# The 400 matmuls of the edge count at fixed addresses instead of in a loop

### What is the reference?

```python
# x [12500, 256]; src, dst [200000] int32, dst sorted
def gat(x):                                   # 2 heads of 128
    Wh = (x @ W_w + W_b).reshape(N, H, D)
    e = leaky_relu(s[src] + t[dst], 0.2)
    ex = exp(e - segment_max(e, src)[src])
    alpha = ex / segment_sum(ex, src)[src]
    agg = segment_sum(alpha[:, :, None] * Wh[dst], src)
    return where(deg > 0, agg, Wh)

def sage(x, W_l, b_l, W_r):
    agg = segment_sum(x[src], dst) / max(deg, 1)[:, None]
    return agg @ W_l + b_l + x @ W_r

x = layernorm(x + gat(x))
x = layernorm(x + sage(relu(sage(x, ...)), ...))
```

### What was edited?

The helper takes the number of the product as a Python integer in place of a register and an offset. The loop of TensorE's program, 23 turns of eight matmuls for each list between a written-out first and last turn, becomes 200 matmuls for each list written out. The products, their order, the operands and the waits are the same.

```diff
             @block.tensor
             def _(pe):
-                def count(q, i, j, first=False, last=False):
-                    ins = pe.matmul(pair_sum[:, q, :], high_hot[:, ds(i * BATCH + j, 1), :, :].rearrange(
-                        "p o h c -> p (o h c)"), low_hot[:, ds(i * BATCH + j, 1), :, :].rearrange(
-                        "p o l c -> p (o l c)"), start=first, stop=last)
+                def count(q, n, first, last):
+                    ins = pe.matmul(pair_sum[:, q, :], high_hot[:, n, :, :].rearrange("p h c -> p (h c)"),
+                                    low_hot[:, n, :, :].rearrange("p l c -> p (l c)"), start=first, stop=last)
                     if last:
                         ins.then_inc(pairs_sum, 1)
 
-                turns_here = EC // (BATCH * BATCH)
+                batches = EC // BATCH
                 for q in range(LISTS):
                     pe.wait_ge(hots, q + 1)
-                    for j in range(BATCH):
-                        count(q, 0, j, first=(j == 0))
-                    with pe.Fori(1, turns_here - 1) as i:
-                        for j in range(BATCH):
-                            count(q, i, j)
-                    for j in range(BATCH):
-                        count(q, turns_here - 1, j, last=(j == BATCH - 1))
+                    for n in range(batches):
+                        count(q, n, first=(n == 0), last=(n == batches - 1))
```

### What does the profiler show before the change?

How to read it: one execution, slowest core, us unless ns; L and a number is a source line. 1 busy time by engine, 2 the same in 40 slices (tenths; PEclk the granted TensorE clock), 3 DMA queues, 4 the chain that set the end, 5 groups by cost and what they waited for, 6 DMA issues and landing times. The chain is left out here.

```text
span 8014.4 us, 141186 instructions
## 1 busy us (share of the span) xinstructions
PE 5744.6 (72%) x26169; PEld 4089.0 (51%) x26170; DVE 5759.5 (72%) x19792; ACT 2456.7 (31%) x8996; POOL 5399.0 (67%) x5466
## 2 busy tenths in 40 slices
PE   4666646999999999996566666666676666666664
PEld 3444424766666666664444444444454444444443
DVE  3889965999999999998455555555545666666666
ACT  0000002999999999993000000000030000000002
POOL 0577753777777777761677777777727777777774
PEclk9555558999999999997777788878797888888887
DMA  0000005333333333337344444444364444444444
GB/s 17 3 3 2 2 11 152 106 106 106 106 106 106 106 106 106 106 98 242 120 118 120 118 118 118 120 118 120 111 214 116 118 118 119 119 118 120 118 120 136
DMA packets 438694, 837.90 MB, mean 105 GB/s; under 512 B 107533, under 2 KB 277649, under 8 KB 438550
## 3 DMA queue, kind: packets, MB, share of 16 engines
q0 software_dynamic: 253440, 658.48, 29.4%
q1 hardware_dynamic: 159585, 152.80, 6.1%
q10 hardware_dynamic: 25591, 25.74, 1.0%
HBM read 741.73 MB, written 94.90 MB: 104 GB/s over the span
## 5 line engine op out<-in xcount | busy, mean ns | idle before, releaser
L1475 POOL DMA_INDIRECT rows_s<-through,wanted_s x3136 | 2971.9, 948 | 992.1 <-issue 933.9
L1988 PE MATMUL part_s<-rows_s,onehot_s 128*128 x6656 | 2194.0, 487 | 1411.0 <-ACTq L1943 1269.1
L1988 PEld LDWEIGHTS part_s<-rows_s,onehot_s 128*128 128x128 f32 x6656 | 1526.5, 240 | 2002.8 <-issue 1746.0
L1475 POOL DMA_INDIRECT rows<-table,wanted x1760 | 1666.4, 947 | 546.2 <-issue 497.7
L2019 DVE SCALAR_TENSOR_TENSOR acc<-part_s,share,acc 128x256 f32 x1664 | 805.6, 484 | 748.5 <-PE part_s L1988 706.0
L2022 DVE TENSOR_TENSOR acc<-acc,part_s 128x257 f32 x1664 | 704.6, 423 | 850.2 <-PE part_s L1988 832.0
L1947 ACT ACTIVATE wanted_s<-row 128x4 int32 x768 | 157.6, 205 | 3753.9 <-DMA rows_s<-through,wanted_s 3147.1
L1610 ACT ACTIVATE weighted<-rows,weighted 128x128 f32<-128x128 f32 x3520 | 1076.1, 389 | 14.2
L1658 PE MATMUL part<-weighted,onehot_g 128*128 128x258 f32 x3520 | 1037.1, 423 | 0.2 <-ACT weighted L1610 0.2
L2006 DVE TENSOR_SCALAR onehot_s<-ramp,spot 128x128 f32<-128x128 f32 x3328 | 1035.7, 312 | 0.0
L784 POOL DMA_INDIRECT list<-moved_w,address_w x416 | 632.1, 1520 | 339.2 <-DVE moved_w L1024 163.9
(11 more groups left out here) (317 smaller groups left out, 6250.1 us busy)
## 6 DMA issues: line engine op xcount, KB each, us to landing
rows_s<-through,wanted_s POOLq DMA_INDIRECT x3136
rows<-table,wanted POOLq DMA_INDIRECT x1760
own<-table SPq DMA_DIRECT2D x14, 896.0 KB, 9.2
x<-total ACTq DMA_DIRECT2D x14, 896.0 KB, 8.5
through<-through_e ACTq DMA_DIRECT2D x14, 896.0 KB, 4.1
own_in_s<-x SPq DMA_DIRECT2D x98, 128.0 KB, 2.8
rest<-own_r_s SPq DMA_DIRECT2D x98, 128.0 KB
rest_m<-rest SPq DMA_DIRECT2D x14, 896.0 KB, 6.9
```

The costliest lines, as they stand in the source:

```text
L1475: pool.indirect_dma_start(out=k.rows[:, at, 0:width], out_offset=None, in_=table[:, :], in_offset=bass.IndirectOffsetOnAxis(ap=k.wanted[:, ...
L1988: pe.matmul(part[:, c, 0:WIDE], onehot[:, j % 4, c, :], k.rows[:, ds(at[c], 1), 0:WIDE], start=True, stop=True).then_inc(summed, 1)
```

### How long did it take before?

| what | value |
|---|---|
| median of 3 executions | 8018.19 us (8016.89 to 8023.29) |
| the profiled execution, its own time | 8016.07 us |
| its span in the profile | 8014.4 us |
| mean granted TensorE clock over the span | 0.839 |
| PE, matmuls | 5744.6 us busy (72%) x26169 |
| DVE | 5759.5 us busy (72%) |
| POOL | 5399.0 us busy (67%) |

### What was expected?

TensorE's two counts, which VectorE waits for, were taken to lie on the path that sets the end. Each list gives back 40 us: 8018.2 - 80 = about 7939 us, range 7925 to 7968 us.

### Did it help?

Run time went down by 0.95%.

| what | before | after |
|---|---|---|
| median of 4 executions | 8018.15 us | 7941.43 us (7940.19 to 7945.91) |
| ratio, with its 95% interval | | 0.9905 [0.9892, 0.9917] |
| the profiled execution, its own time | 8016.07 us | 7945.91 us |
| its span | 8014.4 us | 7944.2 us |
| mean granted TensorE clock | 0.839 | 0.837 |

What follows compares the result with a forecast made beforehand.

Steps and rivals of the forecast that it cites:

- The two waits lie on the path that sets the end: Before 170 us, VectorE waits 52.07 and 43.48 us for TensorE's counts; each list was to give back 40 us.
- The array doesn't bound the loop: In TensorE's count loop, eight matmuls start every 2.39 us, about 0.25 us apart; the array was said not to bound this.
- The change takes away the register arithmetic and the branch: In TensorE's count loop, both go; 0.35 to 0.38 us idle at each turn was put down to issue.
- 0.08 us for a written-out matmul: Cost in the count with weight load, taken from the window sort's 50 matmuls: 16 us a list instead of 56.
- Bringing in 800 instructions that run once could eat 28 us: In the written-out count, a pair held to 0.15 us would leave 26 us a list, 7966 us for the kernel.
- The granted clock could fall during the second count and cost 16 us: A denser count might bring the fall to 0.50 forward into list 1, at 0.16 us a matmul.
- The forecast of the other side, a lower clock in the passes behind: Clock falls earlier, stays low longer in later passes; 1.5% of 7850 us, 118 us, ending at 8057 us; slower had 0.03.

### Why was the prediction right, and where its terms were off?

**The two waits lie on the path that sets the end: right.** It had said that VectorE waits for both counts, that nothing else ends later, and that what the counts lose the kernel gains. VectorE's waits fell by 38.3 us each, 76.6 us together, and the kernel's median by 76.7 us, from 8018.15 to 7941.43 us.

**The array doesn't bound the loop: right, and this is the main cause.** With addresses from registers a fused register operation (74 ns) and an arithmetic one (32 ns) stand in TensorE's own queue ahead of nearly every matmul, and it starts 0.25 us after the one before; written out it starts after 0.087 us. The two operations alone are 0.106 us of the 0.25 us, and the rest lies between the queue's records. With the register addresses kept and 23 turns made into two long ones of 92 matmuls, the pace stayed at 0.25 us and a list took 47.8 us, against 56 before and 17.5 after. So about 30 of the 38 us a list come with the register addresses between matmuls, and 8 with the ends of turns.

**"The change takes away the register arithmetic and the branch": the second half carried nothing by itself.** In the loop with register addresses the idle time of 0.35 to 0.38 us at each turn had been read as a price of the branch. A loop of 23 turns of eight at fixed addresses ran at 0.087 us a matmul, the same as the written-out code, 400 matmuls of both kinds in 34.88 us without a gap, though the queue ran 23 branches of mostly 0.208 us meanwhile. With one operand by register the idle time at a turn was mostly 0.22 to 0.26 us, with two 0.35 to 0.39 us. So the branch showed only together with register addresses; that these use up the queue's lead over the array is argued and not shown.

**0.08 us for a written-out matmul: slightly small, and near by luck.** It is the term that was mis-sized: 17.5 us a list and not 16, which is 3 us of the 80. (The sum as written, 8018.2 less 80, gives 7938 us and not 7939.) It had been taken from the window sort's matmuls, 50 weight and 98 moved columns, by the sum of the two. Those matmuls start every 0.082 us, 98 columns at 1.2 a ns, and every 0.045 us once the clock has risen; the figure carried over because it too was one of the lower level, and 98 is near 104. The nearer row was in the count itself: its first eight matmuls, at fixed addresses, start 0.087 us apart in the kernel before. With 32 moved columns in place of 64, 200 matmuls still took 17.52 us; with 48 weight columns in place of 104 they took 8.8 us, part of it already at a raised clock, and with the clock raised the full ones took 9.85 us. 104 columns in 0.087 us are 1.2 columns a ns, the lower clock level. The Trainium skill (TensorE: Matmul & The Clock Gate, section "LDWEIGHTS (loading the stationary operand)") gives the load of P weight columns as P / 1.2 ns and says that the contraction size plays no part. An estimate by that rule is 86.7 ns here, and the trace agrees at that level, with 87 ns from one matmul to the next; at the upper level it doesn't, since there the same matmuls with their weight loads took 49 ns each, and the measurement decides.

**Bringing in 800 instructions that run once could eat 28 us: it didn't.** The 800 are a weight load and a matmul for each of the 400 products. The 200 matmuls of a list run without one gap, and no slower than the same matmuls in a loop.

**The granted clock could fall during the second count and cost 16 us: it had nothing left to take.** The prediction read the granted clock as 1.00 until the window sort's first matmuls, and that reading was wrong: in the middle of these matmuls, at 203.4 us of the kernel before, their pace doubled, so the clock rose there from the lower level. After the change the profile gave 1.00 during the count, so 0.088 us looked like the upper level. But the same matmuls took 0.049 us each when 200 with 48 weight columns had run ahead of them, and kept 0.087 us behind 200 with 104 weight and 32 moved columns, both in one execution; where the profile did record the rise to 1.00, the pace rose with it. The count therefore ran at the pace of 1.2 GHz, in both lists, with a recorded clock of 1.00. The Trainium skill (the same page, section "Part 1: The HAM clock gate (the "warmup" mystery)") has the half-rate clock as the state in which TensorE starts, and activity as what releases it. The step in pace during the matmuls with 48 weight columns agrees with that. But 34.9 us of matmuls with 104 weight columns, without a gap, did not raise the clock; this difference these runs show as a fact and do not explain.

**The forecast of the other side, a lower clock in the passes behind, didn't come.** The GAT pass ran at a granted clock of 1.00 in both, 1840.1 and 1838.8 us of matmuls in the same 1900 us. From 3000 to 5000 us the clock was 0.85 in both, and from 5000 to 7900 us 0.83 in both. TensorE is over 90% busy only in the GAT pass, and not in all passes behind as the forecast had it: from 5000 to 7900 us of the kernel before it was 64%.

### What carries over to other kernels?

Where small matmuls in a loop start further apart than their columns explain, look for register operations in TensorE's queue: fix the addresses first. Writing the code out is worth it here because that is how they become fixed; the branch itself was free. Check that each wait of the other engine still ends on TensorE after the change; that is what gave 76.7 us of the 77.0 that the stage lost. And compare the pace of the matmuls with their weight columns before a granted clock of 1.00 is believed, above all ahead of the first recorded change.

### What did the hardware show that wasn't expected?

A loop of 23 turns of eight matmuls with their weight loads cost nothing over the same matmuls written out (0.087 us each in both), while with one register operand the matmuls started 0.14 us apart and with two 0.25 us, with an idle time of about 0.22 and 0.35 us at each turn.

The count of 200 matmuls took 17.52 us or 9.85 us in one execution, by what TensorE had run just ahead of it. 200 extra matmuls with 48 weight columns ahead of each list took 8.8 and 8.0 us and brought the count from 17.5 to 9.85 us, so that the operation that uses the sums started at 90.34 us, as good as at 89.16 us without the extra work.

The profile gave a granted clock of 1.00 for 23 as well as for 41 of the matmuls with 48 weight columns in one us, some 49 us into the execution, and 0.50 and 1.00 for the same two paces 27 us later.
